# Second norm's result transposed by one DMA per batch instead of eight TensorE transposes, and half of that norm at the end of an iteration

## The chip, the cores and the metric

One Trainium2 chip, one core. The metric is the device time of one execution in microseconds (us), the median of several runs. The engines are TensorE (PE), VectorE (DVE), ScalarE (ACT), GpSimd (POOL) and SyncE (SP, which only issues DMAs here).

## The reference

Eight sequences of 512 rows and width 256 go through cross-attention to 64 keys each (16 heads of 16), a gated residual, a second layer norm, a product in 8-bit floats, and a second gated residual:

```python
x = x + tanh(g_xattn) * attention(layernorm(x), ctx, ctx, mask, Wq, bq, Wo, bo)
u = layernorm(x).astype(bfloat16)
u8 = (u / s_in).astype(float8_e4m3)          # input of the product
k8 = (kernel / s_k).astype(float8_e4m3)
y = (u8 @ k8 * (s_in * s_k)).astype(bfloat16) + bias
out = x + tanh(g_ffn) * y
```

The change is about `u` and `u8`. The product contracts over the 256 features, so its operand must have features on the partitions, while the norm leaves rows on the partitions: between the two stands a transpose.

## The kernel before, in words

Every engine has a program written out by hand; they meet at semaphores only, so the order of a program is the order of the code. B = 8 batches go through a pipeline. Iteration i (0 to 5) works on several batches at once: c = i is in its exponentials and its weighing of values, f = i + 1 in its scores and row maxima, g = i + 2 in its first norm's transposes and query projection, r = i - 1 in its output projection (`out_project`), first residual (`residual`) and second statistics (`second_stats`), t = i - 2 in its second norm and the 8-bit product (`ffn`), and batch i - 3 in its last addition (`output`) and its store. Iteration 6 and the last batch are written out behind the loop; batches 6 and 7 go through functions named `late_...` there.

The path of one batch t through the part that changes:

- `residual(t, h)` (L876) on DVE, in iteration t + 1, for half h of the rows; `second_stats(t, h)` (L938) behind it gives mean and variance (`mv2`).
- `second_deviation(t, h)` (L465) on POOL: four small instructions for 1/sqrt(var + eps) and the shift, then `norm2_ready` rises.
- `second_norm(t, h)` (L527) on ACT: two ACTIVATEs of 128x256 each give `u` in bfloat16 (group L531), then `u_ready` rises. Both halves stand behind `exp(c, 1)` of iteration t + 2.
- `u_transpose(t)` (L1228) on PE: eight 128x128 transposes (L1234) into the PSUM bank `rear_ps`.
- `u_quantise(t)` (L605) on ACT: one ACTIVATE of 128x1024 from that bank into `u8` (L609), eight-bit floats.
- `ffn(t, h)` (L1238) on PE: four products (L1246) into the same bank `rear_ps`, read by `y_scale` (L617) on ACT, then `add_bias` (L883) and `output` (L888) on DVE, then `store` (L369) by SP.

Around it: `exp(c, g)` (L563, group L566) are four ACTIVATEs of 128x1024 for each batch, which free the two `score` buffers for `scores_by_query` (L1123; groups L1135 and L1141). ACT carries out its program strictly in order; what `u_quantise` waits for holds up the copies of the weighed values (`weighed_copy`, L592) behind it. `add_output_bias(i)` (L438, group L440) on POOL adds a constant row to a whole batch and waits for `reciprocals(i)` (L853) of DVE, whose inputs SP's small DMAs (`den_rows<-weighed`, L347) bring. SP's DMAs all go through one hardware queue: per iteration two mask loads, four denominators, eight pieces of the values, two reciprocals to DRAM, two wide loads of them (`rden_wide<-rden_scratch`, L366) and one store of 512 KB.

Of the kernel before, what the change touches and what calls it, by code (L numbers as in the profile page):

```python
# [66 lines left out]
def build(nc, x, mask, mask_t, ctx_t, wq_t, bq_col, wo_t, bo_row, gates, w_ffn, s_in, s_k, bias_row,  # L67
# [14 lines left out]
    with ExitStack() as ctx:  # L82
# [75 lines left out]
        minus_mean2 = sb("minus_mean2", [P, TILES])  # L158
        u = sb("u", [P, TILES, D], BF16)
        u8 = sb("u8", [P, HALVES, S], FP8)  # L160
        y = sb("y", [P, TILES, D], BF16)
# [8 lines left out]
        shift_b = score[0][:, 0:S].bitcast(BF16)  # L170
        rear_b = rear_ps[:, :].bitcast(BF16)

# [100 lines left out]
        u_ready = sem("u_ready")  # L273
        ut_done = sem("ut_done")
        u8_ready = sem("u8_ready")
# [28 lines left out]
        def has(b):  # L304
            return 0 <= b < B
# [4 lines left out]
        def _(sp):  # L310
# [51 lines left out]
            def spread_reciprocals(c):  # L362
                sp.wait_ge(rden_stored, 32 * (c + 1))
                wait(sp, att_ready, 2 * c)
                for m in range(HALVES):
                    sp.dma_start(rden_wide[:, m], rden_dram[8 * m:8 * (m + 1)].unsqueeze(1).broadcast_to((8, DK, S))).then_inc(  # L366
                        rden_loaded, 16)

            def store(t):  # L369
                sp.wait_ge(out_ready, 2 * t + 2)  # L370
                sp.dma_start(out[t].rearrange("(t p) d -> p t d", p=P), x_all[:, t]).then_inc(stored, 16)

            load_mask(2)
            for c in range(B - 1):
                if has(c + 3):
                    load_mask(c + 3)
                move_denominators(c, 0)
                move_denominators(c, 1)
                merge_values(c, 0)
                store_reciprocals(c)  # L380
                merge_values(c, 1)
                spread_reciprocals(c)
                if has(c - 2):
                    store(c - 2)
            store(B - 3)
# [8 lines left out]
        def _(pool):  # L394
# [94 lines left out]
            for i in range(B - 1):  # L489
                f, g, h, r, t = i + 1, i + 2, i + 3, i - 1, i - 2  # L490
                if has(t):
                    second_deviation(t, 0)
                    second_deviation(t, 1)
                if i == B - 2:
                    add_output_bias(i)
                if has(h):
                    first_deviation(h)
                if has(g):
                    mask_bias_by_key(g)
                if has(r):  # L500
                    attend(r, 0)
                    attend(r, 1)
                if has(g):
                    block_keys(g)
                if i < B - 2:
                    wait(pool, rden_ready, i + 1)
                    add_output_bias(i)
# [10 lines left out]
        def _(act):  # L518
# [8 lines left out]
            def second_norm(t, h):  # L527
                wait(act, norm2_ready, 2 * t + h + 1)
                wait(act, ut_done, t)
                for n in (2 * h, 2 * h + 1):  # L530
                    ins = nc.scalar.activation(u[:, n], x_all[:, t, n], ACT.Identity, bias=minus_mean2[:, n:n + 1],  # L531
                                               scale=rstd2[:, n:n + 1])
                ins.then_inc(u_ready, 1)

            def late_second_norm(h):
                act.wait_ge(late_norm_ready[0], h + 1)
                wait(act, ut_done, B - 2)
                for n in (2 * h, 2 * h + 1):
                    ins = nc.scalar.activation(u[:, n], x_all[:, B - 2, n], ACT.Identity, bias=minus_mean2[:, n:n + 1],
                                               scale=rstd2[:, n:n + 1])  # L540
                ins.then_inc(late_u_ready[0], 1)
# [63 lines left out]
            def u_quantise(t):  # L605
                wait(act, scales_ready, 1)
                wait(act, ut_done, t + 1)
                wait(act, y_done, 2 * t)
                nc.scalar.activation(u8[:], rear_b.rearrange("p (m s) -> p m s", m=HALVES), ACT.Copy,  # L609
                                     scale=sc[:, 3:4], saturate=False).then_inc(u8_ready, 1)  # L610

# [65 lines left out]
            for i in range(B - 2):  # L677
                c, f, g, h, t = i, i + 1, i + 2, i + 3, i - 2
                exp(c, 0)
                exp(c, 1)  # L680
                if i == 0:
                    first_norm(2)
                if has(t):
                    second_norm(t, 0)
                    second_norm(t, 1)
                q_high(f, 1)
                exp(c, 2)
                exp(c, 3)
                values_with_ones(f)
                weighed_copy(c, 0, 0)  # L690
                weighed_copy(c, 0, 1)
                z_high(g, 0)
                if has(t):
                    u_quantise(t)
                weighed_copy(c, 1, 0)
                weighed_copy(c, 1, 1)
                if has(t):
                    y_scale(t, 0)
                z_high(g, 1)
                if has(t):  # L700
                    y_scale(t, 1)
                if has(h):
                    first_norm(h)
                shift_copy(f)
                key_pairs(f)
                q_high(g, 0)

            c, f, t = B - 2, B - 1, B - 4
            exp(c, 0)
            exp(c, 1)  # L710
            second_norm(t, 0)
            second_norm(t, 1)
# [39 lines left out]
        def _(dve):  # L752
# [213 lines left out]
            for i in range(B - 2):  # L966
# [16 lines left out]
                z_low(g, 1)  # L983
                split_max(f)
                if has(t):
                    add_bias(t, 0)
                    add_bias(t, 1)
                reciprocals(c)
                if i == 0:
                    prepare_ffn(2)  # L990
                if has(r):
                    residual(r, 0)
                q_float(g, 0)
                if has(r):
                    second_stats(r, 0)
                    residual(r, 1)
                    second_stats(r, 1)
# [51 lines left out]
        def _(pe):  # L1049
# [177 lines left out]

            def u_transpose(t):  # L1228
                wait(pe, u_ready, 2 * t + 2)
                wait(pe, y_ready, 2 * t)  # L1230
                wait(pe, x1_ready, 2 * t + 2)
                for m in range(HALVES):
                    for n in range(TILES):
                        ins = nc.tensor.transpose(rear_b[:, m * S + n * P:m * S + (n + 1) * P],  # L1234
                                                  u[:, n, m * P:(m + 1) * P], ident_b)
                ins.then_inc(ut_done, 1)

            def ffn(r, h):  # L1238
                if h == 0:
                    wait(pe, wfq_ready, 1)  # L1240
                    wait(pe, u8_ready, r + 1)
                else:
                    wait(pe, y_ready, 2 * r + 1)
# [66 lines left out]
            for i in range(B - 2):  # L1310
# [5 lines left out]
                v_transpose(f)  # L1316
                if has(t):
                    u_transpose(t)
                scores_by_query(f, 0)
# [22 lines left out]
            v_transpose(f)  # L1342
            u_transpose(t)
            scores_by_query(f, 0)
# [17 lines left out]
            last_weigh_values(3)  # L1362
            u_transpose(t)
            last_den_transpose(1)
# [62 lines left out]
```

## Time and profile before

| | us |
|---|---|
| median of 3 runs | 185.67 |
| lowest and highest | 185.48, 187.09 |
| the profiled execution, its whole time | 185.41 |
| its span, first to last instruction | 183.6 |
| one iteration (3 or later), from one first exponential to the next | 18.58 |
| PE, DVE, ACT, POOL busy in the span | 161.9, 138.8, 127.1, 99.9 |

The profile shows one execution. Busy times of PE include time in which a started product waits in the array, so a high share doesn't say by itself that PE is what bounds. Timeline rows give the start, the length, the engine, the line, and in brackets how long the engine was idle before and what ended that. Lengths of neighbours on one engine overlap by about 0.1 us, so steps are taken from start to start.

### The profile page before, as it was taken

What the parts mean: (1) busy time and instruction counts of PE and PEld (TensorE: products, weight loads), DVE (VectorE), ACT (ScalarE), POOL (GpSimd) and SP (SyncE); (2) the same over time, 40 slices, a digit from 0 to 9 for tenths busy, and PEclk for the clock granted to TensorE, in tenths of its full rate; (3) what the DMA queues carried; (4) which work ended last, traced back from release to release, by engine and by line L of the source; (5) the groups of instructions that cost most, each with busy time, mean ns of one, the idle gap of its engine ahead of it and who ended that gap; (6) DMA issues with size and microseconds to landing.
All of it is one profiled execution on the core that took longest, in us unless ns stands there. A gap on an engine that the chain in (4) does not pass through costs nothing.

```text
span 183.6 us, 3743 instructions
## 1 busy us (share of the span) xinstructions
PE 161.9 (88%) x1216; PEld 90.6 (49%) x1216; DVE 138.8 (76%) x297; ACT 127.1 (69%) x223; POOL 99.9 (54%) x138
## 2 busy tenths in 40 slices
PE   7988899766999998999899989998999889999840
PEld 2644432442357544853485348534853555277520
DVE  2477779899389928995899689748987698468984
ACT  2028559874777599759985998599449956762761
POOL 1656062905574887188818890848087733253620
PEclk9999999999999999999999999999999999999995
DMA  5978970001421250115211531242114312610134
GB/s 144 277 205 267 387 215 0 0 14 39 125 75 29 43 169 10 32 38 199 93 32 40 185 108 25 43 168 68 25 34 124 121 32 43 180 48 4 61 112 171
DMA packets 17955, 18.29 MB, mean 100 GB/s; under 512 B 4496, under 2 KB 14224, under 8 KB 17936
## 3 DMA queue, kind: packets, MB, share of 16 engines
q1 hardware_dynamic: 17936, 18.05, 32.8%
q8 instruction: 10, 0.16, 0.4%
q14 instruction: 9, 0.07, 0.1%
HBM read 11.56 MB, written 4.42 MB: 87 GB/s over the span
## 4 chain that ended last, share of the span: by engine, by line
PE 52%; ACT 21%; issue 14%; DVE 10%; DMA 1%; POOL 1%; SPq 0%; ACTq 0%; DVEq 0%; POOLq 0%
ACT probs L566 7%; PE score L1166 5%; PE front_ps L1109 5%; PE den_ps L1225 5%; PE pv_ps L1225 5%; PE score L1294 4%; ACT u L531 3%; PE score L1164 3%; ACT u L609 2%; PE score L1135 2%; PE rear_ps L1246 2%; PE front_ps L1092 2%; PE pv_ps L1184 2%; ACT weighed L599 2%; PE score L1141 2%
## 5 line engine op out<-in xcount | busy, mean ns | idle before, releaser
L833 DVE TENSOR_REDUCE negmax<-score 128x16 f32<-128x1024 f32 x32 | 38.1, 1218 | 20.0 <-PE score L1141 20.0
L566 ACT ACTIVATE probs<-score 128x1024 f32<-128x1024 f32 x32 | 30.9, 1017 | 12.8 <-PE score L1169 12.8
L440 POOL TENSOR_TENSOR x_all<-x_all,bo_tg 128x1024 f32<-128x1024 f32 x8 | 19.2, 2406 | 25.8 <-DVE rden_rows L857 25.8
L430 POOL TENSOR_TENSOR att<-rden_wide,pv 128x512 f32<-128x512 f32 x14 | 17.6, 1277 | 7.1 <-DMA rden_wide<-rden_scratch 6.9
L1141 PE MATMUL score<-k_hi,q_hi 64*128 64x256 f32 x128 | 18.7, 370 | 0.0
L1166 PE MATMUL score<-qf,k_pairs 32*128 32x512 f32 x128 | 18.2, 640 | 0.0
L403 POOL TENSOR_SCALAR mbias<-mask_ti 128x512 bf16<-128x512 int32 x8 | 15.7, 1958 | 3.6 <-PE score L1169 2.8
L1184 PE MATMUL pv_ps<-probs,v_ones 64*32 64x512 f32 x112 | 15.2, 601 | 0.5 <-ACT weighed L599 0.5
L1135 PE MATMUL score<-cb,mbias 64*128 64x512 bf16 x64 | 12.5, 384 | 3.4 <-ACT probs L566 2.8
L1184 PE MATMUL den_ps<-probs,v_ones 64*32 64x512 f32 x112 | 15.2, 601 | 0.0
L523 ACT ACTIVATE z<-x_all,minus_mean,rstd 128x256 f32<-128x256 f32 x28 | 14.5, 591 | 0.0
L828 DVE TENSOR_SCALAR qf<-front_ps,bq 128x512 f32<-128x512 f32 x14 | 10.3, 738 | 4.3 <-PE front_ps L1109 4.2
L816 DVE BATCH_NORM_STATS2 stats<-x_all 128x6 f32<-128x256 f32 x32 | 11.1, 409 | 2.8 <-DMA x_all<-in_x_dram 2.8
L1164 PE MATMUL score<-mbias,cb 64*128 64x512 bf16 x64 | 10.7, 383 | 2.6 <-ACT k_pairs L588 1.3
L1141 PEld LDWEIGHTS score<-k_hi,q_hi 64*128 64x128 f32 x128 | 12.7, 190 | 0.6
L1109 PE MATMUL front_ps<-z_hi,wq_hi 128*128 128x512 f32 x24 | 11.1, 463 | 2.0 <-DVE z_lo L850 1.7
L531 ACT ACTIVATE u<-x_all,minus_mean,rstd 128x256 bf16<-128x256 f32 x24 | 12.5, 594 | 0.0
L561 ACT ACTIVATE q_hi<-qf 128x512 fp32r<-128x512 f32 x14 | 8.7, 623 | 5.0 <-DVE qf L828 4.9
L620 ACT ACTIVATE y<-rear_ps,sc 128x512 bf16<-128x512 f32 x12 | 8.2, 686 | 4.0 <-PE rear_ps L1246 4.0
L615 ACT ACTIVATE shift<-score 128x512 bf16<-128x512 bf16 x8 | 4.8, 600 | 8.8 <-PE score L1148 8.8
L891 DVE SCALAR_TENSOR_TENSOR x_all<-yb,tgate,x_all 128x512 f32<-128x512 bf16 x12 | 10.0, 869 | 0.0
L596 ACT ACTIVATE pv<-pv_ps 128x512 f32<-128x512 f32 x14 | 8.4, 598 | 2.3 <-PE den_ps L1184 2.1
(180 smaller groups left out, 377.3 us busy)
## 6 DMA issues: line engine op xcount, KB each, us to landing
rden_wide<-rden_scratch SPq DMA_DIRECT2D x14, 256.0 KB
out_dram<-x_all SPq DMA_DIRECT2D x6, 512.0 KB, 2.9
x_all<-in_x_dram SPq DMA_DIRECT2D x1, 2560.0 KB, 14.8
mask_ti<-in_mask_t_dram SPq DMA_DIRECT2D x16, 128.0 KB, 4.3
pv<-weighed SPq DMA_DIRECT2D x56, 32.0 KB, 2.0
x_all<-in_x_dram SPq DMA_DIRECT2D x2, 512.0 KB, 6.3
out_dram<-x_all SPq DMA_DIRECT2D x4, 256.0 KB, 2.1
x_all<-in_x_dram SPq DMA_DIRECT2D x2, 256.0 KB, 2.8
```

Of the source, the lines that this page charges most:

```text
L430: pool.tensor_tensor(att[:, m], rden_wide[:, m], pv[r % 2][:, m], ALU.mult).then_inc(att_ready, 1)
L440: pool.tensor_tensor(x_all[:, f], x_all[:, f], bo_tg[:].unsqueeze(1).broadcast_to((P, TILES, D)), ALU.add).then_inc(xres_ready, 1)
L531: ins = nc.scalar.activation(u[:, n], x_all[:, t, n], ACT.Identity, bias=minus_mean2[:, n:n + 1], scale=rstd2[:, n:n + 1])
L566: nc.scalar.activation(probs[:, 2 * g:2 * g + 2], score[g % 2][:, :].rearrange("p (a s) -> p a s", a=2), ACT.Exp, scale=float(DK) ** -0.5) ...
L833: nc.vector.tensor_reduce(negmax[:, n], score[n % 2][:, :].rearrange("p (h j) -> p h j", h=H), AX_X, ALU.max, negate=True).then_inc(max_do ...
L1109: ins = mm(dst[:, :], a[:, k, m * P:(m + 1) * P], b[:, k], start=(n == 0), stop=(n == len(steps) - 1))
L1135: mm(score[t % 2][:, g * S:(g + 1) * S], mbias[p][rows, q_cols], key_ident[rows].unsqueeze(1).broadcast_to((64, 4, P)), start=True, stop=F ...
L1141: ins = mm(dst, q_hi[rows, m, q_cols], k_hi[p][rows, m].rearrange("p i j -> p (i j)"), start=False, stop=(m == 1))
L1164: mm(dst[j], key_ident[rows], mbias[p][rows], start=True, stop=False)
L1166: mm(dst[j], k_pairs[p][pairs[j], m].rearrange("p h j -> p (h j)"), qf[p][pairs[j], m], start=False, stop=False)
L1184: ins = mm((pv_ps, den_ps)[q][32 * j:32 * j + 32, :], v_ones[c % 2][rows, pair], probs[rows, pair], start=True, stop=True)
L1225: ins = mm(dst, att[:, m, t * P:(t + 1) * P], wo[:, m], start=(m == 0), stop=(m == HALVES - 1))
```

## The change

The eight PE transposes of a batch go, for batches 0 to 5 (`late_u_transpose` for batches 6 and 7 stays). In their place SP issues one DMA that transposes `u` (128x1024, bfloat16, 256 KB) into a new SBUF tile `u_rows`. `u_quantise` reads `u_rows` instead of PSUM. SP issues the DMA at the head of its loop, ahead of the store of the batch before. `second_norm(r, 0)` moves from behind `exp(c, 1)` to the end of the iteration before, and with it `second_deviation(r, 0)` on POOL, now ahead of `add_output_bias`. On DVE `residual(r, 0)` comes before `reciprocals`, `second_stats(r, 0)` before `q_float(g, 0)`, and the two `add_bias` after it. The last batch of the loop's kind (5) keeps its norm halves where they were.

```diff
+            def transpose_u(t):
+                sp.wait_ge(u_ready, 2 * t + 2)
+                wait(sp, u8_ready, t)
+                sp.dma_start(u_rows[:], u[:].rearrange("p n d -> p (n d)"), transpose=True).then_inc(ut_moved, 16)
...
             for c in range(B - 1):
+                if has(c - 2):
+                    transpose_u(c - 2)
+                if has(c - 3):
+                    store(c - 3)
                 if has(c + 3):
                     load_mask(c + 3)
...
-                if has(c - 2):
-                    store(c - 2)
+            transpose_u(B - 3)
+            store(B - 4)
             store(B - 3)
...
             def u_quantise(t):
                 wait(act, scales_ready, 1)
-                wait(act, ut_done, t + 1)
+                wait(act, ut_moved, 16 * (t + 1))
                 wait(act, y_done, 2 * t)
-                nc.scalar.activation(u8[:], rear_b.rearrange("p (m s) -> p m s", m=HALVES), ACT.Copy,
-                                     scale=sc[:, 3:4], saturate=False).then_inc(u8_ready, 1)
+                nc.scalar.activation(u8[:].rearrange("p m (n s) -> p m n s", n=TILES),
+                                     u_rows[:].rearrange("p (n m) s -> p m n s", m=HALVES), ACT.Copy, scale=sc[:, 3:4], saturate=False).then_inc(u8_ready, 1)
...
                 if has(t):
-                    second_norm(t, 0)
                     second_norm(t, 1)
...
                 q_high(g, 0)
+                if has(r):
+                    second_norm(r, 0)
...
                 split_max(f)
+                if has(r):
+                    residual(r, 0)
+                reciprocals(c)
+                if has(r):
+                    second_stats(r, 0)
+                q_float(g, 0)
                 if has(t):
                     add_bias(t, 0)
                     add_bias(t, 1)
-                reciprocals(c)
...
-                    residual(r, 0)
-                q_float(g, 0)
-                if has(r):
-                    second_stats(r, 0)
                     residual(r, 1)
                     second_stats(r, 1)
...
                 v_transpose(f)
-                if has(t):
-                    u_transpose(t)
```

In the programs this reads as follows. SP, from the end of one pass of its loop to the middle of the next, before (`L371` is the store, `L318` the masks, `L347` the denominators):

```order
L354 DMA pv<-weighed 16x512 x4
L366 DMA rden_wide<-rden_scratch 128x1x512 x2
L371 DMA out_dram<-x_all 128x4x256
L318 DMA mask_ti<-in_mask_t_dram 64x512 x2
L347 DMA den_rows<-pv 32x1x64
```

and in the changed kernel, where `L372` is the new DMA and `L376` the store:

```order
L354 DMA pv<-weighed 16x512 x4
L366 DMA rden_wide<-rden_scratch 128x1x512 x2
L372 DMA_TRANSPOSE u_rows<-u 128x8x128
L376 DMA out_dram<-x_all 128x4x256
L318 DMA mask_ti<-in_mask_t_dram 64x512 x2
L347 DMA den_rows<-pv 32x1x64
```

The transposing DMA is queued behind the wide loads and ahead of the store, the masks and the denominators.

POOL, at the turn from one iteration to the next, before (`L440` is `add_output_bias`, `L470` to `L476` one `second_deviation`):

```order
L423 TENSOR_TENSOR k_hi<-kT,cf 128x512
L440 TENSOR_TENSOR x_all<-x_all,bo_tg 128x1024
L470 TENSOR_SCALAR vare<-mv 128x2
L472 TENSOR_TENSOR rstd<-vare,minus_half 128x2
L474 TENSOR_TENSOR minus_mean<-mv,rstd 128x2
L476 TENSOR_SCALAR minus_mean<-minus_mean 128x2
L470 TENSOR_SCALAR vare<-mv 128x2
```

and in the changed kernel (`L449` is `add_output_bias`, `L479` to `L485` one `second_deviation`):

```order
L432 TENSOR_TENSOR k_hi<-kT,cf 128x512
L479 TENSOR_SCALAR vare<-mv 128x2
L481 TENSOR_TENSOR rstd<-vare,minus_half 128x2
L483 TENSOR_TENSOR minus_mean<-mv,rstd 128x2
L485 TENSOR_SCALAR minus_mean<-minus_mean 128x2
L449 TENSOR_TENSOR x_all<-x_all,bo_tg 128x1024
L479 TENSOR_SCALAR vare<-mv 128x2
```

The whole-batch addition now stands between the two halves' deviations instead of ahead of both.

ACT behind the last exponentials (batch 7), in the changed kernel (`L541` second norm, `L587` the spreading of the last reciprocals, `L613` a copy, `L619` `u_quantise`, `L630` `y_scale`):

```order
L576 ACTIVATE probs<-score 128x1024 x2
L541 ACTIVATE u<-x_all,minus_mean,rstd 128x256 x2
L587 ACTIVATE rden_x<-rden 128x4x128
L613 ACTIVATE pv<-score 128x512
L619 ACTIVATE u<-u_rows,sc 128x1024
L587 ACTIVATE rden_x<-rden 128x4x128
L630 ACTIVATE y<-rear_ps,sc 128x512 x2
```

The order there is that of before; what `L619` waits for is now the DMA, and the second `L587` stands behind it.

## Rows read from the trace of the kernel before

**Rows 1.** The page, part 4: shares of the chain that ended last.

```profile
PE 52%; ACT 21%; issue 14%; DVE 10%; DMA 1%; POOL 1%; SPq 0%; ACTq 0%; DVEq 0%; POOLq 0%
```

**Rows 2.** One iteration: length, busy PE, PEld, DVE, ACT, POOL, PE clock, DMA share, GB/s.

```profile
81.56:100.14 18.58, 17.93 (x147) 10.61 (x147) 15.25 (x35) 15.72 (x29) 12.61 (x17) 1.00 0.30 91
```

**Rows 3.** The chain in order of time (start, length): the quantisation.

```profile
89.69 1.14 ACT u L609
```

**Rows 4.** Timeline of ACT in that iteration.

```profile
83.38 2.06 ACT L531 ACTIVATE u<-x_all,minus_mean,rstd 128x256 bf16<-128x256 f32 x4
...
97.62 0.62 ACT L561 ACTIVATE q_hi<-qf 128x512 fp32r<-128x512 f32 x1
100.14 1.03 ACT L566 ACTIVATE probs<-score 128x1024 f32<-128x1024 f32 x1 [1.90 <-PE score L1169]
```

**Rows 5.** Timeline of POOL, same iteration and its turn to the next.

```profile
83.02 0.23 POOL L476 TENSOR_SCALAR minus_mean<-minus_mean 128x2 f32<-128x2 f32 x1
...
95.94 2.38 POOL L440 TENSOR_TENSOR x_all<-x_all,bo_tg 128x1024 f32<-128x1024 f32 x1 [4.70 <-DVE rden_rows L857]
98.40 0.22 POOL L470 TENSOR_SCALAR vare<-mv 128x2 f32<-128x2 f32 x1
...
99.79 0.24 POOL L476 TENSOR_SCALAR minus_mean<-minus_mean 128x2 f32<-128x2 f32 x1
```

**Rows 6.** Timeline of DVE, end of that iteration.

```profile
94.30 0.42 DVE L844 TENSOR_TENSOR negmax_b<-negmax,negmax_b 128x256 bf16<-128x256 f32 x1
...
95.31 0.55 DVE L857 RECIPROCAL rden_rows<-den_rows 128x64 f32<-128x64 f32 x1
95.77 0.65 DVE L880 SCALAR_TENSOR_TENSOR x_all<-pv_ps,tgate,x_all 128x512 f32<-128x512 f32 x1
...
97.00 0.74 DVE L941 BATCH_NORM_STATS2 stats<-x_all 128x6 f32<-128x256 f32 x2
97.78 0.25 DVE L946 BATCH_NORM_AGGREGATE mv<-stats 128x2 f32<-128x6 f32 x2
```

**Rows 7.** Timeline of PE: the transposes.

```profile
86.45 0.61 PE L1234 MATMUL rear_ps<-cb,u 128*128 128x128 bf16 x8
```

**Rows 8.** Timeline of SP's issues, same iteration.

```profile
85.68 1.25 SPq L318 DMA_DIRECT2D mask_ti<-in_mask_t_dram  x2
89.35 0.63 SPq L347 DMA_DIRECT2D den_rows<-pv  x1
...
91.93 0.53 SPq L347 DMA_DIRECT2D den_rows<-pv  x1
```

**Rows 9.** The page, part 6: DMAs, KB each, median us from issue to landing.

```profile
pv<-weighed SPq DMA_DIRECT2D x56, 32.0 KB, 2.0
...
out_dram<-x_all SPq DMA_DIRECT2D x4, 256.0 KB, 2.1
x_all<-in_x_dram SPq DMA_DIRECT2D x2, 256.0 KB, 2.8
```

**Rows 10.** Timeline of SP and POOL: two wide loads and who waits for them.

```profile
137.76 1.32 SPq L366 DMA_DIRECT2D rden_wide<-rden_scratch  x2
...
143.45 2.50 POOL L430 TENSOR_TENSOR att<-rden_wide,pv 128x512 f32<-128x512 f32 x2 [2.14 <-DMA rden_wide<-rden_scratch]
```

**Rows 11.** Timeline of ACT in iteration 6.

```profile
139.12 2.06 ACT L531 ACTIVATE u<-x_all,minus_mean,rstd 128x256 bf16<-128x256 f32 x4
...
144.86 1.15 ACT L609 ACTIVATE u<-rear_ps,sc 128x1024 fp8e4<-128x1024 bf16 x1
```

**Rows 12.** Timeline of ACT and PE behind the last exponential.

```profile
158.31 1.09 ACT L531 ACTIVATE u<-x_all,minus_mean,rstd 128x256 bf16<-128x256 f32 x2
...
161.44 1.11 ACT L609 ACTIVATE u<-rear_ps,sc 128x1024 fp8e4<-128x1024 bf16 x1
162.71 0.63 ACT L577 ACTIVATE rden_x<-rden 128x512 f32<-128x512 f32 x1 [0.16 <-DVE rden L873]
...
163.88 1.95 PE L1270 MATMUL front_ps<-wo,att 128*128 128x256 f32 x8
```

More of the change, by code:

```diff
@@ L159, in build @@
         u = sb("u", [P, TILES, D], BF16)
+        u_rows = sb("u_rows", [P, TILES * HALVES, P], BF16)
         u8 = sb("u8", [P, HALVES, S], FP8)
@@ L170, in build @@
         shift_b = score[0][:, 0:S].bitcast(BF16)
-        rear_b = rear_ps[:, :].bitcast(BF16)
         first_zt = front_ps, rear_ps
@@ L273, in build @@
         u_ready = sem("u_ready")
-        ut_done = sem("ut_done")
+        ut_moved = sem("ut_moved")
         u8_ready = sem("u8_ready")
@@ L491, in _ @@
                 if has(t):
-                    second_deviation(t, 0)
                     second_deviation(t, 1)
@@ L505, in _ @@
                 if i < B - 2:
+                    if has(r):
+                        second_deviation(r, 0)
                     wait(pool, rden_ready, i + 1)
@@ L528, in second_norm @@
                 wait(act, norm2_ready, 2 * t + h + 1)
-                wait(act, ut_done, t)
+                wait(act, ut_moved, 16 * t)
                 for n in (2 * h, 2 * h + 1):
@@ L536, in late_second_norm @@
                 act.wait_ge(late_norm_ready[0], h + 1)
-                wait(act, ut_done, B - 2)
+                wait(act, ut_moved, 16 * (B - 2))
                 for n in (2 * h, 2 * h + 1):
@@ L677, in _ @@
             for i in range(B - 2):
-                c, f, g, h, t = i, i + 1, i + 2, i + 3, i - 2
+                c, f, g, h, r, t = i, i + 1, i + 2, i + 3, i - 1, i - 2
                 exp(c, 0)
@@ L710, in _ @@
             exp(c, 1)
-            second_norm(t, 0)
             second_norm(t, 1)
@@ L984, in _ @@
                 split_max(f)
+                if has(r):
+                    residual(r, 0)
+                reciprocals(c)
+                if has(r):
+                    second_stats(r, 0)
+                q_float(g, 0)
                 if has(t):
@@ L1226, in out_project @@
                 ins.then_inc(wo_done, 1)
[L1228 to L1236, printed above, removed]
             def ffn(r, h):
@@ L1241, in ffn @@
                     wait(pe, u8_ready, r + 1)
+                    wait(pe, y_ready, 2 * r)
+                    if r == B - 3:
+                        wait(pe, x1_ready, 2 * r + 2)
                 else:
@@ L1342, in _ @@
             v_transpose(f)
-            u_transpose(t)
             scores_by_query(f, 0)
@@ L1362, in _ @@
             last_weigh_values(3)
-            u_transpose(t)
             last_den_transpose(1)
```

## The prediction, made before the run

> **What bounds the kernel now.** I read the page first, then the chain of waits, then the timelines of one iteration engine by engine, and last those of iteration 6 and of the end. The chain lies mostly on PE with ACT second [rows 1]. In an iteration of 18.58 us PE is busy for 17.93 [rows 2], which looks like PE alone. But a part of that is slack filled by products that wait, and the chain leaves PE for ACT each time: for the second norm's four ACTIVATEs (2.06 us) [rows 4], the exponentials behind them and the quantisation of `u` (1.14 us) [rows 3], and only then can PE start the product that needs it. So in the middle of an iteration ACT's order sets the pace, and at its end PE's. The clock is at its full level in this stretch (1.00, 2.4 GHz) [rows 2] and I expect no change of it. The figures below are for the execution profiled, 185.41 us; the median of the runs shown is 185.67, and they agree within 0.2%. What this kernel's measurement can tell from no change is about 1%, 1.9 us.
>
> **What is removed from PE.** The eight transposes hold PE for 0.61 us from 86.45 [rows 7]. That is no gain by itself: the scores behind them need the exponentials of ACT, so without the transposes PE reaches them earlier and waits longer, unless ACT is earlier too. What counts is how much earlier ACT gets there.
>
> **What ACT gains.** The four ACTIVATEs of the second norm start at 83.38 and end at 85.44 [rows 4]. Two of them take 1.09 [rows 12]; two less free 0.97 us ahead of the exponentials. The moved pair goes behind the copy at 97.62, which ends at 98.24, where ACT is idle for 1.90 us until 100.14 [rows 4], so there it costs nothing as long as its input is there by 99.1.
>
> **What POOL takes back.** Before, the second half's deviation is ready at 83.25, that is 0.13 ahead of the ACTIVATEs [rows 4, 5]. Now the chain on POOL is longer. DVE ends the split of the maxima at 94.72; then come the residual (0.65), the reciprocals (about 0.5) and the statistics with their aggregate, which together take 1.03 (97.00 to 98.03) [rows 6]. That gives 96.9. The first half's deviation takes 1.63 (98.40 to 100.03), the addition 2.38, the second half's deviation 1.63 again [rows 5]: 96.9 + 1.6 + 2.4 + 1.65 = 102.6. One iteration earlier that is 84.0, against 83.25 before. ACT, free at 83.38, waits until about 84.1 and ends the two at 85.1 instead of 85.35: of the 0.97 freed, 0.72 is eaten by the wait for POOL, and **0.25 us for each iteration** remains. The moved pair itself finds its input at 98.55 and ends at 99.55, 0.6 ahead of the exponential. POOL's own later work fits into the 4.70 us that it idles ahead of the addition [rows 5]. The additions of the bias on DVE are only reordered; the output that needs them comes in the next iteration, so they cost nothing. Reading `u_rows` from SBUF instead of PSUM I put at nothing: a 512-wide ACTIVATE with an SBUF source takes 0.62 [rows 4], twice that is 1.24 against 1.14, so it lies between 0 and 0.1 on each of six.
>
> **What the DMA adds.** ACT's quantisation now needs the whole DMA: from the end of the second norm, through SP's issue and the transfer, to the semaphore. No row shows a transposing DMA. From below: a store of the same 256 KB takes 2.1 from issue to landing, a load 2.8 [rows 9]. From above: the two wide loads, 512 KB in all and read in small pieces, take 5.7 from the start of the issue to the product that waits (137.76 to 143.45) [rows 10]. A far end is eight separate blocks one after another, each with the 2.0 us of a 32 KB move [rows 9], 16 us. A transposing DMA writes small pieces, so the wide loads are the nearer kind, but they are two. I take the middle of 2.8 and 5.7, **4.2 us**, and keep both ends.
>
> The rows show plain DMAs only, 256 KB in 2.1 to 2.8 [rows 9]. The Trainium skill, "Advanced Engine Details and Errata", section "X-Bar Transpose (TRN2)", says that transposing DMAs are as fast as regular ones; by that the landing would be at the lower end and the sum below would be -1.25. The skill's "VectorE: DVE Perf Modes", section "The three transpose paths", gives 1309 ns for one 128x128 bfloat16 block by DMA; eight of them in a row would be an estimated 10.5 us, and the time an estimated 224 us. No row of this case shows either.
>
> **Where it has time, and where not.** In the iterations the second norm ends at 85.44 and the quantisation starts at 89.69: 4.25 us [rows 3, 4]. Both move together, so a landing of 4.2 just fits, and every 0.1 above is lost in four iterations (2 to 5). In iteration 6 the same distance is 141.18 to 144.86, 3.68 us [rows 11]: 0.5 us is lost. At the end, batch 5's norm ends at 159.40. The quantisation starts at 161.44 and takes 1.11; behind it on ACT is the spreading of the last reciprocals, which starts at 162.71, and PE's last projections need that one and begin at 163.88 [rows 12]. It may start at 161.6 without harm, 2.2 after the norm, less the 0.05 of a semaphore: 2.1. From there everything to the end hangs on this chain, and PE, which keeps only the order, has nothing to put before it. So 4.2 costs **2.1 us** there. On SP the transposing DMA goes out at about 85.2, ahead of the store and masks, which end their issues at 86.93; SP then has 2.4 us to the first denominators at 89.35, and the pair at 91.93 bounds DVE's reciprocals [rows 8]. An issue of up to some 2.4 us is free, up to 3.7 nearly so. Nothing reads the store, so its delay costs nothing.
>
> **The sum.** Iterations 2 to 5: 4 x -0.25 = -1.0. Iteration 6: -0.25 + 0.5 = +0.25. End: +2.1. Together +1.35, and 185.41 + 1.35 = 186.8. With a landing of 2.1: 5 x -0.25 = -1.25, 184.2. With 5.7: 4 x (1.45 - 0.25) + (2.0 - 0.25) + 3.6 = +10.2, 195.6.
>
> **The rivals.**
> *A, the landing is that of a plain DMA (2.1 to 2.8).* For: the bytes are few, and the queue has just emptied its wide loads. Against: small pieces. It gives 184.2 to 184.8, no difference that can be told. Chance 0.17.
> *B, faster: landing as in A, and POOL does not hold ACT.* Its place is the second norm's second half at 83.4. If the first half's statistics end 0.7 us earlier than my count (DVE's order is new, and its steps overlap), ACT gains 0.97, and then PE's removed 0.6 us is what bounds the gain: 5 x 0.6 = 3.0, so 182.4. It decides from a deviation that is ready by 83.4. Against: the sum of four rows above. Chance 0.15.
> *C, slower: the DMA is late in every iteration.* The place is ACT's quantisation, with the copies of the weighed values behind it; it decides from a landing above 4.25 us, and 5.7 gives 195.6. For: the wide loads show that a DMA of small pieces takes that long, and the transposing one is queued right behind them. Chance 0.23.
> *D, the blocks go one after another.* 16 us gives 4 x 11.5 + 12.1 + 13.9 = +72, 257 us; 8 us gives 4 x 3.5 + 4.1 + 5.9 = +24, 209. Chance 0.07.
> *My forecast*, a landing of 3.3 to 4.8 that the iterations nearly hide and the end doesn't: 0.38.
>
> **How the numbers follow.** The forecast's own range is 185.4 (landing 3.3: -1.25 + 1.2) to 190.2 (landing 4.8: 4 x 0.3 + 0.87 + 2.7 = +4.8). For 8 in 10, A is held from 184.2 down to 183.8, which leaves out most of B, and C up to 195, which leaves out D. Faster by over 1% (below 183.55): B and a little of A, 0.18. Slower by over 1% (above 187.3): C, D and the third of the forecast with landings above 4.3, 0.43. Within: 0.39.
>
> **What would show it.** The landing of the transposing DMA, by ACT's wait ahead of the quantisation, in the iterations (right: near none) and at the end (right: about 2). ACT's wait for POOL of about 0.7 ahead of the norm's second half (right), or none (B). The iteration's period: 18.3 if right, 18.0 for B, above 19 for C. PE without waits for the DMA's product at the end would make the forecast wrong, and so would a period that doesn't follow ACT.

## The result, and the profile after

The changed kernel takes 189.58 us (median of four, 188.58 to 191.0), the kernel before 185.57 in the same comparison: a ratio of 1.020 [1.013, 1.028]. It is slower; whether by 2% or more, that interval leaves open. A second comparison of the same two kernels gave 187.9 (187.55 to 188.9), ratio 1.010 [1.004, 1.016]. Medians are of all executions; ratios leave out slow ones, of which only `e8` below had any (three of its ten).

The profiled execution after is 188.58 us, the fastest of its four; its span is 186.8 and its mean granted clock 0.983. The other three had spans of 187.5 to 189.2 at 0.969 to 0.977 and left no trace, so where the 1.0 us between the traced execution and the median lies is not shown. The two traces of the changed kernel differ by more than 0.1 us only in their first 64 us, so what the change costs is read from stretches of the traces rather than from the medians.

From one first exponential of ScalarE to the next, and from the last such to the end of the span, the two traces divide like this:

| stretch, us | before | after | difference |
|---|---|---|---|
| start to iteration 2 | 62.98 | 63.89 | +0.91 |
| iteration 2 | 18.58 | 18.49 | -0.09 |
| iterations 3 to 5 | 55.73 | 56.71 | +0.98 |
| iteration 6 | 15.45 | 15.77 | +0.32 |
| from 152.74 / 154.86 to the end | 30.86 | 31.94 | +1.08 |

The first line is hardly the change's. Of its 0.91 us, 0.86 stand already ahead of VectorE's first reciprocals, up to which both kernels have the same order. Before and after:

```profile
40.68 0.55 DVE L857 RECIPROCAL rden_rows<-den_rows 128x64 f32<-128x64 f32 x1
...
41.54 0.55 DVE L867 RECIPROCAL rden_rows<-den_rows 128x64 f32<-128x64 f32 x1
```

From there to iteration 2 the new order acts already (on VectorE in iteration 0, on GpSimd and ScalarE at the end of iteration 1), and it takes 22.30 us before, 22.35 after and 21.98 in the second trace of the changed kernel. The other lines of the table are the change's.

The share of the chain that ended last, page part 4 of the changed kernel, answers to [rows 1]:

```profile
PE 39%; POOL 17%; issue 15%; DVE 15%; ACT 11%; DMA 1%; ACTq 0%; POOLq 0%
```

GpSimd went from 1% to 17%. Iteration 3 by windows (columns as in [rows 2], which this row answers to), and the last stretch:

```profile
82.38:101.29 18.91, 17.55 (x139) 10.11 (x139) 15.36 (x35) 16.03 (x29) 13.09 (x18) 1.00 0.41 105
...
154.86:186.80 31.94, 22.09 (x144) 13.24 (x144) 21.85 (x53) 17.41 (x26) 11.33 (x22) 0.90 0.31 96
```

TensorE has 0.38 us less to do and the iteration is 0.33 us longer. ScalarE's timeline of that turn answers to [rows 3, 4]:

```profile
81.02 1.09 ACT L541 ACTIVATE u<-x_all,minus_mean,rstd 128x256 bf16<-128x256 f32 x2 [0.46 <-POOL minus_mean L485]
82.38 1.94 ACT L576 ACTIVATE probs<-score 128x1024 f32<-128x1024 f32 x2 [0.27 <-PE score L1180]
85.51 1.09 ACT L541 ACTIVATE u<-x_all,minus_mean,rstd 128x256 bf16<-128x256 f32 x2 [1.19 <-POOL minus_mean L485]
...
90.85 1.16 ACT L619 ACTIVATE u<-u_rows,sc 128x1024 fp8e4<-128x1024 bf16 x1
```

The moved pair at 81.02 costs nothing, since the exponential behind it waits for TensorE. The quantisation L619 has no wait: the DMA is in time. But the second half of the norm waits 1.19 us for GpSimd, so it starts 3.13 us behind the first exponential, where before the whole norm started 1.82 behind it. In iteration 2 the same row shows the wait that the prediction worked out:

```profile
63.89 1.94 ACT L576 ACTIVATE probs<-score 128x1024 f32<-128x1024 f32 x2 [0.25 <-PE score L1180]
66.58 1.09 ACT L541 ACTIVATE u<-x_all,minus_mean,rstd 128x256 bf16<-128x256 f32 x2 [0.74 <-POOL minus_mean L485]
```

What is different from iteration 3 on stands on GpSimd and VectorE. GpSimd's timeline (it answers to [rows 5]):

```profile
80.94 2.38 POOL L449 TENSOR_TENSOR x_all<-x_all,bo_tg 128x1024 f32<-128x1024 f32 x1
83.41 0.22 POOL L479 TENSOR_SCALAR vare<-mv 128x2 f32<-128x2 f32 x1
83.71 0.71 POOL L481 TENSOR_TENSOR rstd<-vare,minus_half 128x2 f32<-128x2 f32 x1
84.50 0.20 POOL L483 TENSOR_TENSOR minus_mean<-mv,rstd 128x2 f32<-128x2 f32 x1
84.78 0.69 POOL L485 TENSOR_SCALAR minus_mean<-minus_mean 128x2 f32<-128x2 f32 x1
85.55 0.60 POOL L416 TENSOR_SCALAR vare<-mv 128x4 f32<-128x4 f32 x1
```

and VectorE's row beside it:

```profile
84.65 1.41 DVE L901 SCALAR_TENSOR_TENSOR x_all<-yb,tgate,x_all 128x512 f32<-128x512 bf16 x2
```

L485, a write of 128x2 values, takes 0.69 us instead of 0.24 [rows 5] and the next one 0.60: they last as long as VectorE's `output`, which exists from iteration 3 on (its first batch is i - 3). Before, both deviations were over at 83.25 [rows 5], ahead of the same instruction:

```profile
83.82 1.40 DVE L891 SCALAR_TENSOR_TENSOR x_all<-yb,tgate,x_all 128x512 f32<-128x512 bf16 x2
```

The DMA itself, all of `u_rows` in the trace after:

```profile
L372 SPq DMA_TRANSPOSE u_rows<-u x6: 1284/1286/1329, 67.7 to 161.5; - x6
L619 ACT ACTIVATE u<-u_rows,sc x6: 1148/1159/1172, 71.9 to 164.8; 128x1024 fp8e4<-128x1024 bf16 x6
its engine sat idle before it (us, times) until:
  DMA u_rows<-u: 1.2, 1
...
DMA to landing us min/median/max: 3.1/3.2/3.6
```

Its issue holds SP for 1.29 us, and it lands 3.2 us after the issue began. Six times it is used, one time it is waited for: at the end, where ScalarE's rows answer to [rows 12]:

```profile
160.43 1.09 ACT L541 ACTIVATE u<-x_all,minus_mean,rstd 128x256 bf16<-128x256 f32 x2
162.36 0.63 ACT L587 ACTIVATE rden_x<-rden 128x512 f32<-128x512 f32 x1 [0.84 <-DVE rden L883]
162.98 0.60 ACT L613 ACTIVATE pv<-score 128x512 f32<-128x512 f32 x1
164.77 1.15 ACT L619 ACTIVATE u<-u_rows,sc 128x1024 fp8e4<-128x1024 bf16 x1 [1.19 <-DMA u_rows<-u]
165.82 0.61 ACT L587 ACTIVATE rden_x<-rden 128x512 f32<-128x512 f32 x1
```

The norm ends at 161.52, the quantisation starts at 164.77: 3.25 us for the DMA with its semaphores, and 1.08 us more than before in the whole last stretch. The transposing DMAs carry small packets (page, part 2: packets under 512 B rose from 4,496 to 10,832, that is 1,056 for each of the six).

### The profile page after: what moved, and what is told of

It reads as the page before. It is cut to its first block, busy times and chain, and to the rows that moved or that the text cites. A ratio compares the mean times of both kernels' runs of the same rounds, so it can differ in the third digit from the quotient of the medians.

```text
span 186.8 us, 3653 instructions
## 1 busy us (share of the span) xinstructions
PE 160.4 (86%) x1168; PEld 88.0 (47%) x1168; DVE 137.1 (73%) x297; ACT 128.7 (69%) x223; POOL 101.8 (54%) x138
## 2 busy tenths in 40 slices
DMA packets 24291, 19.86 MB, mean 106 GB/s; under 512 B 10832, under 2 KB 20560, under 8 KB 24272
## 4 chain that ended last, share of the span: by engine, by line
PE 39%; POOL 17%; issue 15%; DVE 15%; ACT 11%; DMA 1%; ACTq 0%; POOLq 0%
POOL x_all L449 6%; PE pv_ps L1236 5%; PE score L1298 4%; POOL rstd L481 4%; ACT probs L576 4%; DVE negmax L843 3%; PE score L1146 3%; PE rear_ps L1250 3%; PE front_ps L1103 3%; PE score L1177 2%; PE pv_ps L1195 2%; PE score L1152 2%; PE front_ps L1120 2%; POOL minus_mean L485 2%; DVE stats L951 2%
## 5 line engine op out<-in xcount | busy, mean ns | idle before, releaser
L449 POOL TENSOR_TENSOR x_all<-x_all,bo_tg 128x1024 f32<-128x1024 f32 x8 | 19.5, 2438 | 4.4 <-DVE rden_rows L867 4.4
L479 POOL TENSOR_SCALAR vare<-mv 128x2 f32<-128x2 f32 x12 | 2.7, 228 | 31.7 <-DVE mv L956 31.2
L541 ACT ACTIVATE u<-x_all,minus_mean,rstd 128x256 bf16<-128x256 f32 x24 | 13.1, 593 | 7.8 <-POOL minus_mean L485 7.8
L630 ACT ACTIVATE y<-rear_ps,sc 128x512 bf16<-128x512 f32 x12 | 8.2, 686 | 4.0 <-PE rear_ps L1250 4.0
L1146 PEld LDWEIGHTS score<-cb,mbias 64*128 64x128 bf16 x64 | 3.5, 93 | 15.2 <-issue 14.3
```

What stands on the lines that cost most here:

```text
L449: pool.tensor_tensor(x_all[:, f], x_all[:, f], bo_tg[:].unsqueeze(1).broadcast_to((P, TILES, D)), ALU.add).then_inc(xres_ready, 1)
L1146: mm(score[t % 2][:, g * S:(g + 1) * S], mbias[p][rows, q_cols], key_ident[rows].unsqueeze(1).broadcast_to((64, 4, P)), start=True, stop=F ...
```

## The experiments

Two theories stood at first. *Order*: the iterations got slower because GpSimd's chain, with the whole-batch addition between the two deviations, holds ScalarE; the DMA has no part in it. *DMA*: the DMA and its issue on SP delay the denominators and with them the iteration. All ratios are to the kernel before, on the same chip. Runs of the kernel before lay between 185.1 and 187.3 us there, so a ratio by itself tells apart half a per cent at best; periods of the traces repeat within 0.03 us.

**One half of the change each.** `e1_dma_only` keeps the DMA and puts everything else back:

```diff
                 if has(t):
+                    second_norm(t, 0)
                     second_norm(t, 1)
...
-                if has(r):
-                    second_norm(r, 0)
```

and the same for `second_deviation` on GpSimd and the order on VectorE.

> The changed kernel with its reordering undone: all four ACTIVATEs of the second norm, both deviations and DVE's order stand where they stood before, and only the transpose goes by DMA. My theory (the iterations lose through POOL's order, the end through the DMA's landing of 3.25 us): an iteration of 18.6 us as before, no wait for the DMA inside the iterations, 1.1 us lost at the end, 185.4 + 1.1 = 186.5. Rival (the DMA itself, its issue on SP or its traffic, lengthens the iterations): a period near 18.9 and 188 or more.

It took 187.08 us, ratio 1.004 [1.001, 1.007]. Its periods (first exponential to first exponential, iterations 2 to 5, then iteration 6) are 18.60, 18.57, 18.57, 18.56 and 15.45, those of the kernel before, without a wait for the DMA. The last stretch is 31.87 us, with the wait on ScalarE:

```profile
163.23 1.15 ACT L618 ACTIVATE u<-u_rows,sc 128x1024 fp8e4<-128x1024 bf16 x1 [1.18 <-DMA u_rows<-u]
```

`e2_order_only` is the kernel before, TensorE's transposes included, with the new order on ScalarE, GpSimd and VectorE.

> The kernel before with the reordering alone; the eight transposes stay on PE and there is no transposing DMA. My theory: the period is 18.9 as in the changed kernel, ACT waits 1.2 us for POOL ahead of the second half of the norm, nothing is lost at the end, 185.4 + 4 x 0.3 = 186.6 to 187. Rival (the DMA causes the longer period): 18.6 and 185.4 or less.

It took 186.79 us, ratio 1.005 [1.002, 1.007]; periods 18.54, 18.91, 18.89, 18.90 and 15.76, last stretch 30.95. One iteration by windows:

```profile
100.30:119.19 18.89, 17.96 (x147) 10.60 (x147) 15.34 (x34) 16.02 (x29) 13.08 (x18) 1.00 0.31 88
```

The loss in the iterations is all of the order, the loss at the end all of the DMA. And TensorE's 0.6 us of transposes bring nothing while ScalarE is held: 18.89 us with them, 18.91 without.

**VectorE's output beside GpSimd's deviation.** `e6_output_waits` is the changed kernel with one wait more on VectorE, that moves `output` behind the second half of the norm:

```diff
                 if has(t - 1):
+                    dve.wait_ge(u_ready, 2 * t + 2)
                     output(t - 1, 0)
```

> The changed kernel with one wait more: DVE's two last additions of batch i - 3 start only when ACT has ended the second norm, so that they no longer run beside POOL's second deviation. DVE idles for 2.8 us just there, so the wait costs nothing by itself. My theory (DVE's addition with bfloat16 sources stretches POOL's small instruction from 0.24 to 0.69 us): that instruction is back at 0.24, ACT's wait falls by 0.45, the period is 18.45, the time 1.5 us below the changed kernel. Rival (the instruction is long for another cause): 0.69 and 18.9 stay.

It took 186.8 us, ratio 1.002 [0.999, 1.006]. The periods are 18.49, 18.45, 18.46, 18.45 and 15.34, and the write on GpSimd is short again:

```profile
102.02 0.23 POOL L485 TENSOR_SCALAR minus_mean<-minus_mean 128x2 f32<-128x2 f32 x1
```

The moved `output` now falls on a later small write of GpSimd, which ScalarE needs only later and which takes 0.61 us instead of 0.25:

```profile
104.31 0.61 POOL L422 TENSOR_SCALAR minus_mean<-minus_mean 128x4 f32<-128x4 f32 x1
```

ScalarE's wait for it is 0.75 us now in every iteration, as in iteration 2 of the changed kernel. So the 0.45 us between 0.74 and 1.19 are VectorE's `output`, and the rest is GpSimd's longer chain.

**The addition out of the way, first try.** `e4_bias_late` puts `add_output_bias(i - 1)` behind the second half's deviation:

```diff
                 if has(t):
                     second_deviation(t, 1)
+                if i > 0:
+                    wait(pool, rden_ready, i)
+                    add_output_bias(i - 1)
```

> The changed kernel with one thing moved: POOL's addition of the output bias to a whole batch (2.4 us) goes from between the two halves' deviations to behind the second one. My theory: ACT no longer waits ahead of the norm's second half, the period falls from 18.9 to 18.0 (PE bounds then), the end still loses 1.1: 185.4 - 3.0 + 1.1 = 183.5. Rival (the first half's deviation or DVE's new order holds ACT, not the addition): a wait of 0.7 or more stays and the time is above 186.

It took 186.71 us, ratio 1.003 [1.000, 1.006]: not what was expected. ScalarE's wait at the second half is gone, but the periods are 18.09, 18.67, 18.66, 18.08 and 15.84. The addition now pushes GpSimd's later work, and TensorE waits for it instead:

```profile
111.33 1.99 PE L1236 MATMUL pv_ps<-wo,att 128*128 128x256 f32 x8 [0.30 <-POOL att L439]
```

The push alone does not do it: in iteration 2 the addition stands in the same place and the period is 18.09. What iterations 3 and 4 have besides is VectorE's `output`, which falls on the addition and takes 2.96 us instead of 1.41, and on the two small instructions behind it, 0.56 and 1.38 us instead of the 0.23 and 1.04 of iteration 2:

```profile
102.18 2.96 DVE L901 SCALAR_TENSOR_TENSOR x_all<-yb,tgate,x_all 128x512 f32<-128x512 bf16 x2
...
104.03 0.56 POOL L416 TENSOR_SCALAR vare<-mv 128x4 f32<-128x4 f32 x1
104.66 1.38 POOL L418 TENSOR_TENSOR rstd<-vare,minus_half 128x4 f32<-128x4 f32 x1
```

In iteration 5 these two instructions are not in GpSimd's program (no first norm is left), and the period is 18.08. How the 0.58 us divide further was not separated.

**Second try.** `e8_bias_early` puts it ahead of both deviations and without the wait for the denominators, which only kept it late; GpSimd is idle there:

```diff
                 if i < B - 2:
+                    add_output_bias(i)
                     if has(r):
                         second_deviation(r, 0)
-                    wait(pool, rden_ready, i + 1)
-                    add_output_bias(i)
```

> The changed kernel with POOL's whole-batch addition ahead of both halves' deviations and without its wait for DVE's reciprocals (no data hangs on that wait), so that it runs in the 4.75 us that POOL idles there. Moved behind the second deviation (the run before) it only pushed POOL's work for the next output projection back by 2.4 us, and PE waited for that. My theory: ACT no longer waits for POOL, nor PE for POOL, every iteration takes 18.0 to 18.1 instead of 18.9, the end still loses 1.1: 3.8 us below the changed kernel, 1 to 2 below the kernel before. Rival (the addition of 2.4 us beside DVE's row maxima stretches DVE, and DVE bounds): a period of 18.4 or more.

`e7_changed_again` is the changed kernel itself, beside it.

> The changed kernel itself once more, as the measure for the three beside it on the same chip. Expected: period 18.9, a wait for the DMA of 1.2 us at the end, 3 to 4 us above the kernel before.

`e9_early_tail_pe` is `e8` with batch 5, the one at the end, transposed on TensorE as before.

> As e8_bias_early, and batch 5, the last one before the end, goes through the eight PE transposes of before instead of the DMA. My theory: the loss of 1.1 us at the end is the wait for this one DMA, so this is 1.1 below e8_bias_early, 2.5 to 3 below the kernel before. Rival (the end is longer for another cause, such as the store that is issued later): no difference from e8_bias_early.

`e8` took 186.0 us, ratio 0.998 [0.994, 1.002]; `e7` the 187.9 told above, with periods 18.51, 18.90, 18.90, 18.90 and 15.77; `e9` 185.08, ratio 0.993 [0.990, 0.996]. In `e8` and `e9` the period is 18.07 to 18.10, and 14.94 in iteration 6: 0.8 us less than in `e7`. `e9`'s last stretch is 30.98 instead of 31.9. The totals moved less than expected: `e8` is 1.9 us below `e7` and not 3.8, `e9` is 1.1 below the kernel before and not 2.5 to 3, and `e7` is 1.7 above it and not 3 to 4. Both `e8` and `e9` start iteration 2 late, at 64.8 to 64.9. From VectorE's first reciprocals to there they take 22.97 and 23.19 us, where the kernels without the early addition take 21.75 to 22.42. VectorE's row in iteration 1 of `e9` shows one instruction that explains such a delay:

```profile
57.38 2.21 DVE L856 CAST negmax_b<-negmax 128x256 bf16<-128x256 f32 x1
```

and GpSimd's of the same trace:

```profile
57.05 2.39 POOL L450 TENSOR_TENSOR x_all<-x_all,bo_tg 128x1024 f32<-128x1024 f32 x1
```

The cast takes 0.28 us where GpSimd is idle; in iteration 1 the early addition falls on it. TensorE then waits 0.58 us for the maxima that the cast begins.

**The last stretch by order.** `e10_early_tail_order` keeps the DMA for batch 5 and lets other work go ahead of what waits for it: `last_spread_reciprocals(1)` ahead of `u_quantise` on ScalarE, and on TensorE

```diff
-            ffn(t, 0)
             last_rden_transpose(1)
             late_out_project(0, 0)
+            ffn(t, 0)
             late_out_project(0, 1)
```

> As e8_bias_early, with the DMA kept for batch 5 but hidden: ACT spreads the last reciprocals before it quantises batch 5, and PE does the last transpose and the first late projection before batch 5's product. My theory: the landing of 3.25 us is then covered, the same 1.1 us as in e9_early_tail_pe comes back. Rival (PE's product of batch 5 becomes late where it now stands, or the copies behind it): less than half of it comes back.

It took 186.72 us, ratio 1.004 [1.000, 1.008], worse than `e9`; from `e8` the intervals do not part it. Its addition in iteration 1 starts a little earlier against the cast, and falls on the instruction behind it, which takes 0.42 us alone:

```profile
57.28 2.48 DVE L853 TENSOR_TENSOR negmax_b<-negmax,negmax_b 128x256 bf16<-128x256 f32 x1
```

Iteration 2 is as late as in `e8` (23.57 us from the first reciprocals). In the last stretch the DMA is hidden, the first late projection comes as early as in `e9`; but the product now delays the second, and TensorE idles once for 1.90 us where in `e9` it is 0.85:

```profile
171.02 0.40 PE L1281 MATMUL front_ps<-cb,u 128*128 128x128 bf16 x4 [1.90 <-ACT u L548]
171.25 2.59 PE L1273 MATMUL score<-wo,qf 128*128 128x256 f32 x8
```

Windows of the same trace around it:

```profile
168.00:171.00 3.00, 1.11 (x6) 0.64 (x4) 2.93 (x10) 1.20 (x3) 2.35 (x6) 1.00 0.00 0
171.00:172.50 1.50, 1.48 (x10) 1.36 (x11) 1.43 (x6) 0.49 (x1) 0.81 (x3) 0.97 0.00 0
172.50:175.00 2.50, 2.50 (x12) 1.56 (x10) 1.77 (x4) 1.86 (x4) 1.35 (x2) 0.50 0.37 131
```

Behind the stretch with little work the granted clock is 0.50, the lower of the two levels (1.2 GHz), and the eight products take 2.59 us; in `e9` the clock is 1.00 over the same window and they take 1.95:

```profile
172.50:175.00 2.50, 1.58 (x12) 0.84 (x12) 2.40 (x9) 1.38 (x3) 1.34 (x3) 1.00 0.59 210
...
170.15 1.95 PE L1289 MATMUL score<-wo,qf 128*128 128x256 f32 x8
```

The last stretch of `e10` is 33.06 us. How much of the 2 us over `e9` is the clock and how much the order was not separated.

**Both put together, and what the DMA is worth.** `e11_early_from_2` is `e9` with the early addition from iteration 2 on only; `e12_early_all_pe` is the same without any transposing DMA.

```diff
-                if i < B - 2:
+                if i < 2:
+                    if has(r):
+                        second_deviation(r, 0)
+                    wait(pool, rden_ready, i + 1)
+                    add_output_bias(i)
+                elif i < B - 2:
                     add_output_bias(i)
-                    if has(r):
-                        second_deviation(r, 0)
+                    second_deviation(r, 0)
```

> The kernel of e9 with one change: in iterations 0 and 1 GpSimd's whole-batch addition stands again behind the wait for the denominators, and only from iteration 2 on is it ahead of the first half's deviation. In e8 and e9 the first exponential of iteration 2 starts at 64.9, in the runs with the old order between 62.7 and 63.9. Their traces show in iteration 1 VectorE's CAST of 128x256 (L856) at 57.38 with 2.21 us beside GpSimd's addition at 57.05 (2.39 us), where it takes 0.28 us with the addition late. Theory (the stretched CAST is the start-up loss): the CAST is 0.28 us again and iteration 2 starts 1.0 to 1.9 us earlier, at about 63.4; iteration 2 itself is then 18.5 instead of 18.1, since the addition of iteration 1 is again beside the second half's deviation; iterations 3 to 5 stay at 18.09 and iteration 6 at 14.9. Sum: about 1 us under e9, some 184.1 us, ratio about 0.988. Rival (the start is late for another reason, or the iterations take back what the start gives): iteration 2 starts at 64.9 again, or iteration 2 takes 19 us or more, and the time is e9's, 185.1.

> The kernel of e11 without any transposing DMA: u is transposed by TensorE in every iteration (eight 128x128 transposes a batch, 0.61 us), so it is the kernel before with the changed order of the norm and the early addition. It prices the DMA itself where GpSimd no longer holds ScalarE. Theory 1 (in e9 TensorE waits for nearly nothing, so it bounds the iteration of 18.09 and its 0.61 us of transposes come back): 18.5 to 18.7 in iterations 3 to 5, 15.1 to 15.5 in iteration 6, 2 to 3 us above e11, about 186.3. Theory 2 (something else bounds 18.09, by the first step of the prediction the transposes are no gain by themselves): 18.1 as in e11 and the same time within 0.5 us, about 184.2.

`e11` took 183.85 us, ratio 0.988 [0.981, 0.994]: it beats both kernels. The cast is 0.28 us again:

```profile
57.03 0.28 DVE L860 CAST negmax_b<-negmax 128x256 bf16<-128x256 f32 x1
```

Iteration 2 starts at 63.19 (21.89 us from the first reciprocals) and takes 18.58, the next three 18.10, 18.08 and 18.11, iteration 6 14.94. `e12` took 185.48 us, ratio 0.997 [0.994, 1.001], 1.6 above `e11` where 2 to 3 were expected. One iteration by windows, of `e11`

```profile
99.87:117.95 18.08, 17.64 (x139) 10.10 (x139) 15.40 (x34) 16.16 (x28) 12.56 (x17) 1.00 0.41 106
```

and of `e12`

```profile
99.19:117.73 18.54, 17.93 (x147) 10.56 (x147) 15.37 (x34) 16.21 (x29) 12.58 (x17) 1.00 0.29 89
```

Here, with ScalarE no longer held, the DMA is worth 0.44 us per iteration out of TensorE's 0.61. Iteration 6 gives nothing (14.94 against 14.86). Of what parts the two medians, iterations 3 to 5 are 1.31 us. The two traces differ in two more places that are not the DMA's: `e12` starts iteration 2 earlier by 1.06 us, and its last stretch is 31.48 us at a granted clock of 0.87 against 31.00 at 0.91.

## Why the prediction came out as it did

The measured time lies in the range by luck, not by the steps of the sum. With the landing that was measured, 3.25 us, the prediction's own sum gives -1.25 + 1.15, that is 185.3 us, just below the forecast's own range of 185.4 to 190.2. One step had the wrong sign and one was too high: ScalarE's gain came out at +1.21 us (-0.09 + 0.98 + 0.32) where -1.25 was summed, the landing at +1.08 where +2.6 was. The two misses, +2.46 and -1.52, partly cancel, and the changed stretches show +2.29 us against the sum's +1.35. The trace's start adds 0.91, nearly all of it ahead of anything that changed, and the median lies 1.0 above the traced execution, which no trace explains. Why VectorE's first reciprocals come between 40.38 and 41.93 us in kernels that are alike up to there stays open too.

The period that was to show a right forecast, 18.3 us, was 18.91. The chance of over 1% slower was put on late landings (C, D, a third of the forecast), and none of these came.

- **"PE's 0.61 us is no gain by itself"** held for this change: 18.89 us with the transposes, 18.91 without (`e2` and after), 18.57 and 18.58 with the old order (`e1` and before). It is not a general truth of this kernel: once GpSimd lets ScalarE go, the DMA brings 0.44 us (`e11`, `e12`). Rival B named that condition, and `e8` met it with an iteration 0.49 us shorter than before, where B had 0.6.
- **"ACT gains 0.25 us for each iteration"** is the step that failed. Its wait of 0.72 us for GpSimd was measured as 0.74 in iteration 2, but only 0.09 us were gained there: the second half starts 2.69 us behind the first exponential instead of 1.82, so the wait puts it off by 0.87, since neighbours on an engine overlap by about 0.1 us and a wait ends that overlap. From iteration 3 on the wait was 1.19, the second half stood 1.31 us later than before (3.13 against 1.82), and against the 0.97 freed that is the +0.33 us measured. Of the 1.31, 0.72 were counted, 0.45 are VectorE's `output`, and about 0.13 the lost overlap. The sum counted each deviation at its length in the old place and didn't ask what VectorE does beside it in the new one. `e6` shows this cause: with VectorE's `output` moved, the periods are 0.09 to 0.13 shorter than before.
- **"The moved pair costs nothing", "the reordered additions cost nothing", "the quantisation from SBUF costs 0 to 0.1"** held: no wait behind the pair but TensorE's, and 1.16 us against 1.14 [rows 3].
- **The landing, taken as 4.2 us,** is 3.25. It lies between the plain load of 2.8 [rows 9] and the middle that was chosen; the wide loads were the farther neighbour, not the nearer.
- **The slack of 4.25 us in the iterations** was right: 86.60 to 90.85 after is 4.25 again. With 3.25 nothing is lost there, nor in iteration 6, where 0.5 was expected and `e1` shows 15.45 as before.
- **The end**: its 2.1 us of slack and a landing of 3.25 give 1.15, and 1.01 (`e1`) and 1.08 (after) were measured. The mechanism was right, and only the landing was too high. The 0.05 us that the sum gave a semaphore stand in no row by themselves.
- **SP's issue**, 1.29 us, stayed within the 2.4 that were free. Rivals C and D did not happen.

Eight 128x128 blocks in one transposing DMA landed after 3.2 us. By the 1309 ns for one block of the Trainium skill, "VectorE: DVE Perf Modes", section "The three transpose paths", added up eight times, it would have been an estimated 10.5; the trace speaks against adding it up. The skill's rule in "Advanced Engine Details and Errata", section "X-Bar Transpose (TRN2)", that transposing DMAs are as fast as regular ones, comes near but gives too little: 3.2 us here, 2.1 for a plain store and 2.9 for a plain load of the same bytes.

## What to carry to other kernels

When an engine's work is moved, price it in its new place: write down what the other engines run at that moment, and look for pairs of GpSimd and VectorE instructions in SBUF, because a small instruction there took three times as long (0.24 to 0.69 us) and a cast eight times (0.28 to 2.21). Look first for who holds the engine that an unloaded one waits for: here the DMA saved nothing until a single addition on a third engine was put where that engine was idle, and then it saved 0.44 of the 0.61 us that it had removed. A transfer that is hidden in the steady state must be looked at again at the end of the program, where nothing is left to cover it; the old way can stay for that one batch.

## What the runs showed of the hardware that was not expected

VectorE and GpSimd hold each other up for some instructions and not for others. GpSimd's write of 128x2 took 0.69 us instead of 0.24 beside VectorE's L901, and VectorE's cast of 128x256 from float32 to bfloat16 took 2.21 us instead of 0.28 beside GpSimd's addition of 2.39. VectorE's statistics at 97.00, with one input in SBUF, took 0.74 us in the middle of GpSimd's addition of 95.94 to 98.32 [rows 5, 6], and 0.69 in the trace after, where GpSimd is idle. A VectorE instruction with two inputs in SBUF was stretched in the kernel before too, beside GpSimd's addition of 41.31 to 43.97, and was short in the trace after, where that addition was over. Before and after:

```profile
41.81 2.71 DVE L806 TENSOR_TENSOR wf_q<-wf,wf_e 128x512 bf16<-128x512 fp8e4 x1
...
45.11 0.69 DVE L816 TENSOR_TENSOR wf_q<-wf,wf_e 128x512 bf16<-128x512 fp8e4 x1
```

GpSimd's small write and VectorE's cast ended 0.1 to 0.15 us behind the other engine's: the GpSimd write at 85.47, VectorE's first `output` at about 85.36 (84.65 and half of 1.41), and the cast at 59.59, GpSimd's addition at 59.44.

This is what the Trainium skill, "SBUF — State Buffer", section "SBUF: two separate sides", describes: one pair of SBUF ports is shared by the two engines under an exclusive lock. A VectorE instruction needs it when it runs in a two-port mode, or when it has two SBUF inputs and the GpSimd instruction beside it reads SBUF; whichever of the two starts first holds it for its whole length, and the other waits. The trace agrees: L901, L806 and L853 have two SBUF inputs and the statistics one; L901 had started 0.13 us ahead of the write that it held up (84.65, 84.78), GpSimd's additions 0.33 and 0.50 ahead of the cast and of L806, and the stretched instructions end right behind the others. That the cast runs in a two-port mode is not shown by a row; its 2.21 us fit it.
